# Label chunks of the pairs' stretch issued by GpSimd on its own DMA queue

**Profiler page.** How to read it: one execution, slowest core, us unless ns; L and a number is a source line. 1 busy time by engine, 2 the same in 40 slices (tenths; PEclk the granted TensorE clock), 3 DMA queues, 4 the chain that set the end, 5 groups by cost and what they waited for, 6 DMA issues and landing times.

```text
span 1049.4 us, 13090 instructions
## 1 busy us (share of the span) xinstructions
PE 877.9 (84%) x3514; PEld 646.5 (62%) x3514; DVE 777.4 (74%) x2810; ACT 569.6 (54%) x1583; POOL 324.9 (31%) x359
## 2 busy tenths in 40 slices
PE   1466889999999999999979999999999999880212
PEld 0245556677667777777757777777777766650212
DVE  4881896876989899598748784397778556779673
ACT  2642597857947567543424532443534368766443
POOL 7777747471423400002000000200000203336773
PEclk9688899999999999999989999999999999995555
DMA  8645997899867767588899988988899999989992
GB/s 253 239 118 131 313 351 260 298 322 312 283 207 241 236 209 224 209 298 299 295 423 413 415 311 335 272 326 350 325 352 375 343 409 408 412 312 426 424 425 124
DMA packets 88238, 322.10 MB, mean 307 GB/s; under 512 B 12034, under 2 KB 47564, under 8 KB 77924
## 3 DMA queue, kind: packets, MB, share of 16 engines
q1 hardware_dynamic: 75108, 287.64, 73.1%
q0 software_dynamic: 12288, 33.29, 10.9%
q10 hardware_dynamic: 768, 0.34, 0.1%
HBM read 320.24 MB, written 0.95 MB: 306 GB/s over the span
## 4 chain that ended last, share of the span: by engine, by line
PE 59%; DMA 17%; DVE 11%; POOL 5%; issue 4%; ACT 3%; SPq 1%; ACTq 0%; POOLq 0%; DVEq 0%
PE acc L1197 50%; DMA raw<-in_w 8%; DMA stream<-in_lab 7%; POOL stream L677 5%; PE xp L1146 4%; DVE room L746 3%; DVE early L794 3%; DMA second<-h_rows 2%; DVE stream L884 2%; PE xp L1176 2%; DVE cross L825 2%; ACT raw L974 1%; ACT xp L918 1%; PE xp L1256 1%; DMA h_rows<-hT 1%
## 5 line engine op out<-in xcount | busy, mean ns | idle before, releaser
L1197 PE MATMUL acc<-raw,cross 128*128 128x300 f32 (+1 forms) x2840 | 740.5, 421 | 37.4 <-DVE cross L828 18.8
L1197 PEld LDWEIGHTS acc<-raw,cross 128*128 128x128 f32 (+1 forms) x2840 | 539.9, 192 | 227.9 <-issue 27.4
L974 ACT ACTIVATE raw<-raw,g 128x300 f32<-128x300 f32 (+2 forms) x850 | 383.9, 532 | 240.6 <-DMA raw<-in_w 235.8
L825 DVE TENSOR_TENSOR cross<-first,second 128x640 f32<-128x640 f32 (+1 forms) x276 | 222.6, 823 | 135.4 <-DMA second<-h_rows 74.2
L677 POOL DMA_INDIRECT stream<-in_pair,idx x200 | 201.0, 1005 | 145.8 <-DVE early L794 64.1
L884 DVE CUSTOM_DVE_ANT_0 stream<-stream,xp 128x300 f32<-128x300 f32 x489 | 193.0, 460 | 10.3 <-DMA stream<-in_lab 9.9
L746 DVE SCALAR_TENSOR_TENSOR room<-stream,wsc 128x300 f32<-128x300 f32 x400 | 167.1, 467 | 16.8 <-DMA stream<-in_pair,idx 16.8
L700 POOL DMA_DIRECT2D room<-h_rows x30 | 20.6, 1000 | 451.4 <-DVE cross L837 334.7
L918 ACT ACTIVATE xp<-stream 128x300 f32<-128x300 f32 x200 | 84.2, 421 | 42.4 <-DMA stream<-in_pair,idx 37.4
L712 POOL TENSOR_TENSOR stream<-stream,o 128x300 f32<-128x300 f32 x71 | 61.8, 901 | 95.7 <-DMA stream<-in_lab 93.6
L794 DVE SCALAR_TENSOR_TENSOR early<-stream,room,early 128x301 f32<-128x301 f32 x192 | 90.3, 525 | 0.0
(11 more groups left out here) (91 smaller groups left out, 332.4 us busy)
## 6 DMA issues: line engine op xcount, KB each, us to landing
raw<-in_w SPq DMA_DIRECT2D x178, 750.0 KB, 6.1
stream<-in_lab SPq DMA_DIRECT2D x56, 1500.0 KB, 11.7
spare<-in_lab SPq DMA_DIRECT2D x9, 1500.0 KB, 12.0
early<-in_lab SPq DMA_DIRECT2D x9, 1500.0 KB, 13.8
second<-h_rows SPq DMA_DIRECT2D x44, 256.0 KB
raw<-in_lab SPq DMA_DIRECT2D x4, 1500.0 KB, 30.3
second<-h_rows SPq DMA_DIRECT2D x38, 128.0 KB
stream<-in_pair,idx POOLq DMA_INDIRECT x200, 4.3
```

Source lines behind the costliest of these rows:

```text
L825: ins = dve.tensor_tensor(cross[:, x % CR, 0:n, :], first[:, t, DG * s:DG * s + n, :], other.unsqueeze(1).broadcast_to([P, n, P]), ALU.mult)
L974: act.activation(tile, tile, ACT.Copy, scale=g[0:rows_of(u, k), DG * u + k:DG * u + k + 1])\
L1197: ins = pe.matmul(acc[:, t, 0:E], cross[0:rows, x % CR, k, :], raw[0:rows, v % RAWS, k * E:(k + 1) * E], start=False, stop=x == DONE[t] an ...
```

**Starting point.**

| what | us |
|---|---|
| time, median of 3 (1049.75 to 1051.48) | 1050.85 |
| profiled execution, its own time | 1051.22 |
| its span | 1049.4 |
| busy TensorE (PE) | 877.9 |
| busy VectorE (DVE) | 777.4 |
| busy ScalarE (ACT) | 569.6 |
| busy GpSimd (POOL) | 324.9 |

**Computes.**

```python
h = jnp.concatenate([q1, q2], axis=1) @ w5 + b5
f6 = h @ w6 + b6
iu, ju = jnp.triu_indices(E, k=1)          # E = 300
g = (v @ v.T)[iu, ju]
cross = h[:, iu] * h[:, ju] * g
f7 = cross @ w7 + b7
out8 = jnp.concatenate([f6, f7], axis=1) @ w8 + b8
return jnp.einsum('bu,bku->bk', out8, label_embedding)   # label_embedding: 512 x 200 x 300
...
h = jnp.maximum(h @ W_top1 + b_top1, 0.0)
h = jnp.maximum(h @ W_top2 + b_top2, 0.0)
y = h @ W_top3
```

**Change tried.** GpSimd issues chunks 0 to 55 itself (`label_loads`), each behind the wait for its buffer: the first eight behind the attention that leaves their place, the others behind VectorE's use of the chunk that had the buffer (`s_lu`). The loads of GpSimd's `last_load` stand between them. SyncE keeps chunks 56 to 79, and loses the label code in its loop over visits. The chunks have semaphores of their own for either issuer.

```diff
-PREFETCH = [(SUMMED[GROUPS - 3] + 2, GROUPS - 3), ...
+LEFT_BY = (GROUPS - 3,) + 3 * (GROUPS - 2,) + (SBUFS - 4) * (GROUPS - 1,)
...
+STREAMED = len(LABEL_X) + SBUFS
...
+        def loaded_labels(c):
+
+            n = label_slot(c)[0]
+            lo, hi = (0, STREAMED) if c < STREAMED else (STREAMED, CHUNKS)
+            return (s_labg if c < STREAMED else s_lab)[n], 16 * sum(label_slot(m)[0] == n for m in range(lo, c + 1))
...
             for v in range(RAWS, len(VISITS)):
...
-                while sent < SBUFS and PREFETCH[sent][0] <= now:
-
-                    sp.wait_ge(s_add, adds(PREFETCH[sent][1] + 1, 0))
-                    if sent == SBUFS - 1:
-                        sp.wait_ge(s_hx, BT)
-                    if HOMES[sent] == SBUFS - 1:
-
-                        sp.wait_ge(s_cr, DONE[0] + 1)
-                    label_load(sent)
-                    sent += 1
...
-                while sent >= SBUFS and sent - SBUFS in LABEL_X and sent < MORE + SBUFS \
-                        and later(LABEL_X[sent - SBUFS], 8) <= now:
-                    label_load(sent)
-                    sent += 1
-            for c in range(sent, CHUNKS):
+            for c in range(STREAMED, CHUNKS):
...
-            for t in range(BT):
+            def label_loads(lo, x):
+
+
+                c = lo
+                while c < SBUFS or (c < STREAMED and LABEL_X[c - SBUFS] <= x):
+                    n = label_slot(c)[0]
+                    if c < SBUFS:
+
+                        pool.wait_ge(s_add, adds(LEFT_BY[c] + 1, 0))
+                        if c == SBUFS - 1:
+                            pool.wait_ge(s_hx, BT)
+                        if HOMES[c] == SBUFS - 1:
+
+                            pool.wait_ge(s_cr, DONE[0] + 1)
+                    else:
+                        pool.wait_ge(s_lu, chunk_before(c) + 1)
+                    pool.dma_start(labels(c), a["lab"][c]).then_inc(s_labg[n], 16)
+                    c += 1
+                return c
+
+            last_load(0)
+            loaded = label_loads(0, SUMMED[GROUPS - 1])
+            for t in range(1, BT):
                 last_load(t)
+                loaded = label_loads(loaded, DONE[t])
 
             for c in range(len(LABEL_X), CHUNKS):
                 t = c // LC
                 pool.wait_ge(s_o8t, 2 * t + 1)
-                n, turn = label_slot(c)
-                pool.wait_ge(s_lab[n], 16 * turn)
+                pool.wait_ge(*loaded_labels(c))
...
-                n, turn = label_slot(c)
-                dve.wait_ge(s_lab[n], 16 * turn)
+                dve.wait_ge(*loaded_labels(c))
```

More of the change, by code:

```diff
@@ L284 @@
 SUMMED = {j: max(x for x, steps in VECTOR.items() if ("add", j, FP - 1) in steps) for j in range(GROUPS - 3, GROUPS)}
-PREFETCH = [(SUMMED[GROUPS - 3] + 2, GROUPS - 3), (SUMMED[GROUPS - 2] + 2, GROUPS - 2), (SUMMED[GROUPS - 2] + 6, GROUPS - 2),
-            (max(SUMMED[GROUPS - 2] + 10, DONE[0] + 2), GROUPS - 2)]
-PREFETCH += [(SUMMED[GROUPS - 1] + 2 + 4 * n, GROUPS - 1) for n in range(SBUFS - 5)] + [(H_AT[BT - 1] + 6, GROUPS - 1)]
+LEFT_BY = (GROUPS - 3,) + 3 * (GROUPS - 2,) + (SBUFS - 4) * (GROUPS - 1,)
 HOMES = (2, 3, 4, 7, 5, 0, 1, 6)
@@ L431, in build @@
         s_sc = sem("w7_scaled")
+        s_labg = [sem(f"labels_loaded_by_gpsimd_{n}") for n in range(SBUFS)]
         s_lab = [sem(f"labels_loaded_{n}") for n in range(TBUFS)]
@@ L609, in _ @@
             first_left(0)
-            sent, filled = 0, SR
+            filled = SR
             for v in range(RAWS, len(VISITS)):
```

**Forecast.** From about 440 us to the end of the pairs, TensorE was taken to set the pace as long as its weights arrive. Sum: 1050.85 - 8 + 1 = about 1044 us, 8 in 10 between 1031 and 1056.

**Effect.** The edit cost 2.9% of the run time.

The changed kernel takes 1080.6 us (median of 4, 1076.62 to 1081.33), the kernel before 1050.67 us beside it: ratio 1.0288, 95% interval 1.027 to 1.0307. The profiled execution took 1081.33 us, its span is 1079.5 us. The bytes moved are the same, 322.10 MB. On GpSimd's queue they grew from 33.29 to 119.30 MB, on SyncE's they fell from 287.64 to 201.62 MB.

What follows compares the result with a forecast made beforehand.

Steps and rivals of the forecast that it cites:

- A weight load shares the engines with labels, and half would do: From about 440 us, two-tile visits: 750 KB of weights per about 5 us need well under half of the 421 GB/s moved.
- 8 us back: After 500 us: of 9.9 us for 17 and 23 matmuls lost while weights waited behind labels, about 8 us return.
- the row of chunks: At 512 us SyncE had put three label chunks, 1.5 MB each, ahead of a weight load; moving labels ends this wait.
- GpSimd's products crowd behind the last issue and may cost about 1 us: GpSimd issues all 56 chunks before its first product, so its products crowd behind the last issue: about 1 us slower.
- Zero for the single-tile visits: Near the end, DMA-bound visits: label chunks leaving earlier take from weights what they later give back, counted as zero.
- The tail moves with the end of TensorE: After the pairs, loads go on as buffers come free; this hangs on TensorE's end, so the tail moves with it.
- The strongest way to slower: Single-tile visits: labels take half of DMA, weights late for 34 visits, late products hold tail buffers: about 1058 us; slower 0.22.

**Why the prediction was wrong.**

**The cause of the 30 us.** Two things that the change set going lie on the path one after the other. Label chunks issued at once on GpSimd's queue starved the weights around 520 to 560 us (the stretch from the last pairs of batch tile 0 to those of tile 1 grew by 11.6 us). And GpSimd's label load just ahead of a run of 28 products kept VectorE out of one pair product for 19.42 us near the end of the pairs (the stretch from tile 2 to tile 3 grew by 15.9 us). With GpSimd's products held until the pairs were over and eight of the chunks spaced about 9 us apart, the otherwise unchanged new kernel took 1046.05 us in place of 1080.6.

**A weight load shares the engines with labels, and half would do: the step that failed first.** I expected the two queues to share the bytes about evenly, and 8 us back. They shared the turns: between 520 and 536 us 595 packets of labels with 6.34 MB and 596 of SyncE's queue with 0.30 MB, small loads ahead of the weights; SyncE could ask for the next weights only at 536.78 us. With the labels held until the first factors had landed (1076.62 us), it was 600 and 597 packets with 6.43 and 1.98 MB in 20 us, about 99 GB/s where weights alone need about 150. The term was +11.6 us in place of -8. The Trainium skill, page "DMA: Bandwidth & Descriptors", section "Queues, rings and completion order", states that each engine takes turns between queues a packet at a time; these counts agree. In the old single queue, order protected the weights: a load stood behind some chunks, but behind no more than those (25.80 us for the one on the chain of waits).

I also took the row of chunks for a product of SyncE's order alone. GpSimd's order makes one too. GpSimd stood 25.01 us in front of its eighth chunk, until the end of the attention let it go at 500 us, and then issued ten other loads; meanwhile VectorE freed four more buffers, one after the other (478.6 to 500.1 us). So five chunks went out within 4 us, as five had gone out from SyncE (511.58 to 514.87 us) before. The 8 us were there: with the chunks spaced, TensorE lost 4 matmuls between 520 and 580 us in place of 41 before the change, and the stretch from tile 0 to tile 1 took 238.9 us against 247.4 before. The second queue alone did not win them; with spacing it did. Whether spacing in SyncE's own queue would have won as much was not run.

**GpSimd's products crowd behind the last issue and may cost about 1 us: the second step that failed.** The crowding was foreseen, the price was not. I priced lateness, and lateness is free here: in the kernel before, the products held back until VectorE had used its 48 chunks, some 60 us later, gave 1049.89 us. What cost was one load of GpSimd's own ahead of the run: added alone to that kernel with held products it gave 1070.33 us, with a pair product of 22.22 us. In the changed kernel, holding the products until after the pairs gave 11.6 us back.

**Zero for the single-tile visits: mis-sized.** In the four kernels that had the labels on GpSimd's queue and the products held until after the pairs, the stretch from tile 2 to tile 3 took 106.8 to 108.6 us, against 103.2 before: 4 to 5 us. Some 3 us of that lie in one wait: TensorE waits 4.14 to 4.64 us for the very last weights of the pairs, 1.17 us before. Why those weights came late is open.

**The tail moves with the end of TensorE: right.** From the end of the pairs to the end of the span it took 109.4 us before and 108.9 us after. The strongest way to slower that I named, 1058 us, had weights late in the single-tile visits, which cost 4 to 5 us, and late products that hold back buffers of the tail, which cost nothing; it held neither the burst nor the long product.

**What to carry to other kernels.**

A single queue is also an order. Moving bulk loads to a second queue takes that order away, and then packets decide: here those of the long rows won over those of the short ones, and all bulk loads that had a free buffer competed at once. Space them by the consumer's progress, not by free buffers alone, above all where the other queue has least to spare. And before an engine is given loads to issue, look at what it computes right after them and which engine it runs beside: here one load ahead of GpSimd's products cost 20 us of VectorE.

**What the runs showed of the hardware.**

- VectorE and GpSimd take turns on products of two SBUF operands: two VectorE products took 1.76 us in place of 0.89 beside a run of GpSimd's. VectorE's label products, whose second operand is in PSUM, kept their 0.46 us beside the same run. The Trainium skill, page "SBUF — State Buffer", section "SBUF: two separate sides", states that the two engines share a port pair as an exclusive lock, held for a whole instruction, also against VectorE operations with two SBUF inputs. The turns agree. A lock held for one instruction does not account for the 19.42 us (changed kernel) and 22.22 us (one load added): there VectorE was kept out by 25 to 28 GpSimd instructions in a row, and here the measurement decides. That GpSimd's own load just ahead makes the difference is shown (1070.33 us with it, 1049.89 us without); by what mechanism is open.
- SyncE's issue of four small loads took 22.55 us in place of 1.77 us while labels filled the other queue and its own moved 0.30 MB in 16 us: the engine that issued was held too, with all that stands later in its program.
- Rows of 3,000 bytes on GpSimd's queue moved in packets of 4.8 KB (6.78 MB / 1412), rows of 12,000 bytes in packets of 10.7 KB: the unit of a turn is not the row.
